# One transpose of 64 columns in place of four of 16 for the negated row maxima of an attention part

### What does this kernel compute?

```python
attn = jax.nn.softmax(jnp.einsum('bhqd,bhkd->bhqk', q, k) * scale, axis=-1)
out = jnp.einsum('bhqk,bhkd->bhqd', attn, v)
...
x = _layernorm(x + _L0_attn_ref(x, ...), axis=-1)
x = _layernorm(x + _L0_xattn_ref(x, ctx_1024, ctx_1024, ...), axis=-1)
```

### What does the change do?

For each half pass, `maxtr` issues one transpose of all 64 columns of `MB` (2 row halves x high/low x 4 pairs x 4 query tiles) where it issued four of 16 columns. The result stands on 64 partitions with 128 elements in place of 16 partitions with 512; `negmax` copies that shape. `MB` is laid out with the query tile innermost, and `maxrows` reads `MX` and writes `MB` in that order. The two DMAs from `NM` move the same 32 KB in 64 rows of 512 bytes in place of 16 rows of 2 KB. `NM` is now 128 x 128, and a spacer keeps the later addresses as they were.

```diff
-            MB = sb("MB", [P, 2, 4, 2, 2, 4], F32R)
-            NM = sb("NM", [32, S], F32R)
+            MB = sb("MB", [P, 2, 2, 2, 4, 4], F32R)
+            NM = sb("NM", [P, P], F32R)
+            sb("room7", [P, 384], F32)
...
             def maxtr(vb, half):
                 pe.wait_ge(sem["max_parts"], 2 * (2 * vb + half + 1))
                 bank = vacant(pe, "maxtr", vb, half)
-                for qt in range(4):
-                    m = pe.transpose(PS[0:16, bank, qt * P:(qt + 1) * P], f(MB[:, half, qt]).rearrange("p r a n -> p (r a n)"), ident[:])
-                m.then_inc(fills("maxtr", vb, half), 1)
+                pe.transpose(PS[0:64, bank, 0:P], f(MB[:, half]).rearrange("p r a n q -> p (r a n q)"), ident[:]).then_inc(fills("maxtr", vb, half), 1)
...
-                act.activation(NM[0:16], PS[0:16, TURNS["maxtr", vb, half][0], :], ACT.Copy, scale=-1.0).then_inc(drains("maxtr", vb, half), 1)
+                act.activation(NM[0:64], PS[0:64, TURNS["maxtr", vb, half][0], 0:P], ACT.Copy, scale=-1.0).then_inc(drains("maxtr", vb, half), 1)
...
             def maxrows(vb, half):
-                src = MX[:, vb % 2, half].rearrange("p q (r n) -> p q r n", r=2)
-                hi, lo = (MB[:, half, :, :, k] for k in range(2))
+                src = MX[:, vb % 2, half].rearrange("p q (r n) -> p r n q", r=2)
+                hi, lo = (MB[:, half, :, k] for k in range(2))
...
-                    sp.dma_start(f(QS[31:P:32, s, 4 * half:4 * half + 4]), f(NM[16:32])).then_inc(sem[f"rows{s}{half}"], 16)
+                    sp.dma_start(f(QS[31:P:32, s, 4 * half:4 * half + 4]).rearrange("c n (q i) -> c (n q) i", q=4), f(NM[64:P])).then_inc(sem[f"rows{s}{half}"], 16)
...
-                sp.dma_start(f(QS[31:P:32, vb % 2, 4 * half:4 * half + 4]), f(NM[0:16])).then_inc(sem["negmax_in"], 16)
+                sp.dma_start(f(QS[31:P:32, vb % 2, 4 * half:4 * half + 4]).rearrange("c n (q i) -> c (n q) i", q=4), f(NM[0:64])).then_inc(sem["negmax_in"], 16)
```

### Where does the old version spend its time?

How to read it: one execution, slowest core, us unless ns; L and a number is a source line. 1 busy time by engine, 2 the same in 40 slices (tenths; PEclk the granted TensorE clock), 3 DMA queues, 4 the chain that set the end, 5 groups by cost and what they waited for, 6 DMA issues and landing times.

```text
span 2101.9 us, 47112 instructions
## 1 busy us (share of the span) xinstructions
PE 2009.2 (96%) x15216; PEld 1465.4 (70%) x15216; DVE 1663.8 (79%) x3989; ACT 1481.0 (70%) x3418; POOL 1351.8 (64%) x1378
## 2 busy tenths in 40 slices
PE   5999999999999999789999998999899999999997
PEld 4445555555555554368989887888688898887887
DVE  7888888888888889478888886565488888886775
ACT  2688888888888888557777776554377777775443
POOL 3445566544444443778989885554488888875775
PEclk8899999999999999899999999999999999999999
DMA  4233333433333335256554553100355545551211
GB/s 136 82 110 115 115 106 116 129 120 111 115 115 126 134 136 173 73 120 146 109 129 101 117 111 100 57 16 1 85 110 110 128 104 117 109 117 50 65 59 46
DMA packets 191083, 216.30 MB, mean 103 GB/s; under 512 B 24128, under 2 KB 117056, under 8 KB 190848
## 3 DMA queue, kind: packets, MB, share of 16 engines
q1 hardware_dynamic: 188288, 204.90, 36.1%
q0 software_dynamic: 2560, 8.39, 1.1%
HBM read 47.14 MB, written 29.89 MB: 37 GB/s over the span
## 4 chain that ended last, share of the span: by engine, by line
PE 86%; DVE 6%; POOL 2%; ACT 2%; SPq 2%; issue 2%; DMA 1%; POOLq 0%; ACTq 0%; DVEq 0%
PE PS L685 11%; PE PS L522 11%; PE PS L524 10%; PE PS L523 10%; PE PS L669 10%; PE PS L654 5%; PE PS L775 5%; PE PS L799 5%; PE PS L784 4%; PE PS L590 4%; PE PS L759 2%; PE PS L636 2%; PE PS L702 2%; SPq L1565 2%; DVE MX L1102 1%
## 5 line engine op out<-in xcount | busy, mean ns | idle before, releaser
L1102 DVE TENSOR_REDUCE MX<-PS 128x1 f32<-128x512 f32 x1024 | 641.9, 682 | 96.0 <-PE PS L654 92.7
L927 ACT ACTIVATE PT<-PS 128x512 f32<-128x512 f32 x1024 | 552.3, 614 | 93.0 <-PE PS L669 90.3
L669 PE MATMUL PS<-QS,KS 64*128 64x512 f32 x1024 | 365.8, 436 | 6.7 <-ACT PT L927 4.7
L654 PE MATMUL PS<-KS,QS 64*128 64x512 f32 x1024 | 350.9, 432 | 4.2 <-DMA KS<-HL 0.9
L669 PEld LDWEIGHTS PS<-QS,KS 64*128 64x128 f32 x1024 | 164.3, 185 | 251.9 <-issue 216.3
L1472 POOL TENSOR_TENSOR PB<-PB,RC 128x512 f32<-128x512 f32 (+1 forms) x256 | 273.2, 1077 | 53.9 <-DVE RC L1224 53.9
L685 PE MATMUL PS<-PT,VP 128*17 128x512 f32 x2048 | 270.3, 600 | 4.1 <-ACT OT L934 3.2
L988 ACT ACTIVATE PB<-PB,NMf 128x256 f32<-128x256 f32 (+1 forms) x512 | 245.5, 490 | 12.4 <-DVE NMf L1215 12.1
L1215 DVE CUSTOM_DVE_ANT_0 PB<-PS,mk 128x256 f32<-128x256 f32 (+1 forms) x512 | 178.3, 386 | 62.1 <-PE PS L775 55.8
L1452 POOL TENSOR_TENSOR RI<-RI,mhalf 128x8 f32<-128x8 f32 x128 | 212.8, 1662 | 10.7
L654 PEld LDWEIGHTS PS<-KS,QS 64*128 64x128 f32 x1024 | 168.3, 187 | 48.0 <-issue 36.5
(11 more groups left out here) (188 smaller groups left out, 4797.0 us busy)
## 6 DMA issues: line engine op xcount, KB each, us to landing
qT<-QN SPq DMA_DIRECT2D x384, 128.0 KB
kT<-kT SPq DMA_DIRECT2D x256, 128.0 KB
od<-OT SPq DMA_DIRECT2D x64, 256.0 KB, 2.7
QS<-HL SPq DMA_DIRECT2D x96, 128.0 KB
KS<-HL SPq DMA_DIRECT2D x96, 128.0 KB
QS<-HL SPq DMA_DIRECT2D x48, 256.0 KB
KS<-HL SPq DMA_DIRECT2D x48, 256.0 KB
OC<-od SPq DMA_DIRECT2D x32, 256.0 KB
```

The source lines that it names most:

```text
L654: pe.matmul(PS[:, bank, :], QS[rows, s, h // 2, qt * P:(qt + 1) * P], KS[rows, s, h // 2, :], start=True, stop=True).then_inc(fills("amax" ...
L669: pe.matmul(PS[:, bank, :], KS[rows, s, pair, kt * P:(kt + 1) * P], QS[rows, s, pair, :], start=True, stop=True).then_inc(fills("score", v ...
L927: act.activation(PT[:, kt % 2, 2 * i + half], PS[:, TURNS["score", vb, g, kt, half, i][0], :], ACT.Exp).then_inc(drains("score", vb, g, kt ...
L1102: dve.tensor_reduce(MX[:, vb % 2, h // 8, qt, c:c + 1], PS[:, TURNS["amax", vb, h, qt][0], :], AX, ALU.max).then_inc(drains("amax", vb, h, ...
```

### How long did it take before?

| | before |
|---|---|
| median of 3 runs | 2108.06 us (2107.99 to 2108.07) |
| profiled execution, span of its records | 2101.9 us |
| PE busy over the span | 2009.2 us (96%) |
| DVE / ACT / POOL busy | 79% / 70% / 64% |
| chain that ended last | PE 86%, DVE 6%, POOL 2%, ACT 2%, SP queue 2%, issue 2%, DMA 1% |

### What was expected?

The prediction took TensorE to bound the kernel where the change acts: 11 us gained from removed transposes less 1 us for the finer transfer, about 10 us. Likeliest was 2098 us, range 2094 to 2105.

### What happened to the run time?

About level: a run takes 0.33% less time than it did.

| | before | changed |
|---|---|---|
| median, beside each other | 2107.99 us (7 runs, 2105.88 to 2110.61) | 2099.60 us (7 runs, 2096.20 to 2105.38) |
| profiled execution, span | 2101.9 us | 2094.4 us |
| ratio | 1 | 0.9967, 95% interval 0.9955 to 0.9979 |

By the ratio the change is worth 0.33%, about 7 us; by the two profiled spans, 7.5 us. A pass is one batch in one of the two attentions (`vb` 0 to 15), and a half pass is eight of its heads, with one group of transposes.

The account below looks back on a forecast made before the run.

Parts of the forecast that it names:

- TensorE sets the time here, and the transposes lie on its chain: Where the change acts, TensorE is busy 792.38 of 800 us, and the chain of waits runs through the maxima's transposes.
- ScalarE's shorter copy is off the chain: ScalarE's 570 ns copy of the transposed maxima gets shorter, with a quarter of the elements per partition, off the chain.
- The finer transfer may give back up to 1 us: DMAs with four times as many rows of a quarter the size: 0 to 1 us taken back for later maxima.
- The rival of the prediction: Finer transfer delays the cross-attention's second-half scores: 0.8 us in 32 places, 26 us against 11, about 2123 us; slower 0.04.
- The size of one group, 0.33 to 0.40 us: Removing three of four transposes on TensorE gives 0.40 us a group if evenly priced; 0.33 us was estimated.
- the single transpose lasts as long as one did: TensorE's one wider transpose should last as before, passing the same 128 identity columns; only the operand loaded ahead is wider.
- All 32 groups gain alike: The saving per group of transposes was counted for 32 groups, 10.5 to 13 us, all on TensorE's order of work.
- The forecast of 10 us: Whole-kernel gain: 11 us from the removed transposes less 1 us for the finer transfer, about 10 us.

### Why was the prediction right, and which step missed?

**The main cause.** The time fell from 2107.99 to 2099.60 us (ratio 0.9967, 0.9955 to 0.9979) because TensorE, which sets the end in this part, issues one transpose where it issued four: the group takes 0.23 us to the next matmul in place of 0.53. With the transpose issued four times and everything else as changed, the kernel took 2108.0 us, ratio 1.0004: the whole gain was gone.

**TensorE sets the time here, and the transposes lie on its chain: right.** It was busy for 792.38 of 800 us before and for 785.57 after. At each group of transposes the products with the values come 0.30 us earlier, in three of the four kinds of half pass, and of the 7.8 us gained at the groups only 0.3 are given back between them.

**ScalarE's shorter copy is off the chain: right.** It fell from 570 to 278 ns. Stretched again to 597 ns by writing each row four times, it left the kernel at 2099.25 us, ratio 0.9964 (0.9950 to 0.9978).

**The finer transfer may give back up to 1 us: it gave back nothing that can be told.** TensorE waited for it twice, 1.4 us in all, in both kernels; the first wait got 0.23 us shorter and the second 0.15 us longer. The rival of the prediction, a transfer over a microsecond later in each half pass and a time of 2123 us, did not occur.

**The size of one group, 0.33 to 0.40 us: missed, it is 0.30.** The group was to lose three of four transposes, 0.40 us if all cost the same and an estimated 0.33 if the first cost more. Transposes that follow each other start 0.11 us apart (541.989, 542.102, 542.211, 542.321 us in one group), so three are 0.33 us, the lower of the two. The last of the group then takes 0.20 us until the next product with the values, and the single one with 64 columns 0.23: its duration is 299 ns where it was 273, and its weight load 109 ns where it was 90. The claim that the single transpose lasts as long as one did was 26 ns off. The Trainium skill, in "TensorE: Matmul & The Clock Gate", Part 4: PE-mode transpose, gives about 275 ns for a 128x128 bf16 transpose within one kernel and says that the access latency dominates. The trace agrees on the duration with 273 ns for fp32, and its starts 0.11 us apart show why the duration is not the price of one more transpose in a row.

**All 32 groups gain alike: missed, and this is the step that failed.** Seven of them, the second halves of all cross-attention passes but the last, gain only 0.06 to 0.08 us. The prediction multiplied one price by 32 and did not ask what stands behind the transposes. There an amax and a score stand between them and the product with the values, and each waits for a PSUM bank, one of the eight parts of `PS`: in the changed kernel the amax starts 0.14 us after ScalarE's exponentiation has given back its bank, and the score 0.14 us after VectorE's reduction has given back the other. Of the old group's 0.53 us, 0.47 ran inside that wait. That is shown by moving the transposes behind the two matmuls: the kernel before got 0.47 us longer in each of those half passes, the changed one 0.23, and the gain between the two was then 0.30 us there as everywhere.

**The sum.** Of the 31 groups behind the first product with the values, 23 gain 0.30 us and seven 0.06, together 7.3 us; the last, with no amax behind it, was read at 0.46, which makes 7.8. From the first to the last product with the values the traces show 805.54 - 798.06 = 7.5 us. The forecast of 10 us took 11 for the transposes and gave 1 back for the transfer. In the traces the transposes come to 7.8, and the transfer to nothing that can be told. The predicted 2098 us lies 1.6 us under the median, within the range of 2094 to 2105, but by the ratio the gain was 7 us and not 10. In part that is luck: the transposes were taken for 11 us, and the 1 us held back for the transfer, which cost nothing that can be told, covered a third of what was too much.

### What carries over to other kernels?

Price an instruction in a row on TensorE by the distance of its start to the next start (0.11 us here), not by its duration (273 ns), and read what its removal frees off the chain, from the group's first start to the start of the stage behind it. Then look at what stands directly behind each place where the saving falls: where it is a matmul whose bank another engine still holds, the old work was hidden in that wait and its removal gives back only what stood out (0.06 of 0.30 us). Which engine holds the bank is read from the kernel's own list of banks; the last engine to end before the matmul can be another. Such work is in a good place there: moved behind the waiting matmuls, the single transpose cost 0.23 us more a pass and the four 0.47.

### What did the runs show of the hardware?

- A matmul that waited for a PSUM bank started 0.14 us after the end of the instruction that read the bank, ScalarE's (0.143 to 0.146 us) as well as VectorE's (0.139 to 0.143 us).
- An fp32 transpose of 64 columns against the 128x128 identity has nearly the price of one of 16 columns: 299 against 273 ns, 0.23 us to the next product when alone; four in a row took 0.56 us with 64 columns each and 0.53 with 16.
- ScalarE's copy goes by the elements of a partition, hardly by the number of partitions: 16x512 took 570 ns, 64x512 with a repeated source 597, 64x128 278. That is (597 - 278) / 384 = 0.83 ns for each further element. The Trainium skill, "ScalarE: Activation LUTs", Step-by-step: what each stage is for, states 0.833 ns an element, whatever the function; the trace agrees.
- The same 32 KB between SBUF tiles in 64 rows of 512 bytes in place of 16 rows of 2 KB left TensorE's two waits for it at 1.4 us in sum and its issue at 0.58 us (0.60 before). When a transfer lands is not in these traces.
